# Where SyncE issues weight parts among its loads of keys, and which engine issues the copies of the new values

### What is the reference?

```python
# x is (B=32, S=32, 512); D=128, 32 query heads, 8 key/value heads, 64 pages of 32 tokens, 16 pages a row
q = rope(rmsnorm(x @ Wq.T)); k = rope(rmsnorm(x @ Wk.T)); v = x @ Wv.T
kc, vc = k_cache[block_table], v_cache[block_table]        # 512 old keys and values a row
k_all, v_all = concat([kc, k]), concat([vc, v])            # and the 32 new ones
scores = where(valid, q . k_all * SCALE, -1e30)
x = x + (softmax(scores) . v_all) @ Wo.T
x = x + conditional_mix(x)       # a 32x32 matrix per row
x = x + x @ (W + delta).T + b    # delta: a sum over 32 integer matrices of 512x512
x = x + adapter(x)               # low rank, one of 8 per row
```

### What was edited?

On SyncE's list, the weight parts that stood ahead of a round's keys (argument `landing`) move. Parts named `early` stand behind the keys of batch 0, the running sum and the integer matrix, and ahead of the keys of batch 1. Part 2 of the projection's weights, `late`, stands behind the keys of batch 2. The new values of all rounds but round 0 are issued by ScalarE, in a new function `load_values` called after the round's last copy; SyncE's own function keeps only the call for round 0 and loses its wait for `pv_done`. ScalarE's 16 issues of keys move from steps 0 to 4 (6, 4, 2, 2, 2) to steps 0 to 2 (6, 5, 5).

```diff
-KEYS_AT = {0: range(0, 6), 1: range(6, 10), 2: range(10, 12), 3: range(12, 14), 4: range(14, 16)}
+KEYS_AT = {0: range(0, 6), 1: range(6, 11), 2: range(11, 16)}
...
-            def load_round(m, i, kg, ki, store=True, load=True, landing=()):
+            def load_round(m, i, kg, ki, store=True, load=True, early=(), late=(), first=False):
...
                 if store:
                     store_stream(m - 3, i + (TILES - 3))
-                for load_part, g, part in landing:
-                    load_part(g, part)
                 if kg is not None:
                     load_keys(m - 1, kg, ki, 0)
                 if load:
                     load_stream(m - 2, i + (TILES - 2))
                 load_deltas(m - 1)
+                for load_part, g, part in early:
+                    load_part(g, part)
                 for b in range(1, 2) if kg is not None else ():
                     load_keys(m - 1, kg, ki, b)
...
                 for b in range(2, SP_B) if kg is not None else ():
                     load_keys(m - 1, kg, ki, b)
-                load_values(m - 1)
+                if first:
+                    load_values(0)
+                for load_part, g, part in late:
+                    load_part(g, part)
...
                 load_weights(g, 0)
-                load_round(g * TILES, 0, g - 1, TILES - 1, landing=((load_weights, g, 1), (load_weights, g, 2)))
-                load_round(g * TILES + 1, 1, g, 0, landing=((load_output_weights, g, 0),))
-                load_round(g * TILES + 2, 2, g, 1, landing=((load_output_weights, g, 1),))
+                load_round(g * TILES, 0, g - 1, TILES - 1, early=((load_weights, g, 1),), late=((load_weights, g, 2),))
+                load_round(g * TILES + 1, 1, g, 0, early=((load_output_weights, g, 0),))
+                load_round(g * TILES + 2, 2, g, 1, early=((load_output_weights, g, 1),))
...
+            def load_values(m):
+
+                act.wait_ge(s["v_sb"], m + 1)
+                act.wait_ge(s["pv_done"], m * PAIRS)
+                act.sem_inc(s["act_waits"], 1)
+                for b in range(BT):
+                    act.dma_start(v_new[0:S, b, :], v_nat[S * b:S * (b + 1), :]).then_inc(s["vnew_in"], 16)
...
                 take_outputs(n, 1)
+                if not last:
+                    load_values(n + 1)
```

More of the change, by code:

```diff
@@ L306, in load_values @@
                 sp.sem_inc(s["sync_waits"], 1)
-                if not (isinstance(m, int) and m == 0):
-                    sp.wait_ge(s["pv_done"], m * PAIRS)
-                    sp.sem_inc(s["sync_waits"], 1)
                 for b in range(BT):
@@ L314, in _ @@
             load_output_weights(0, 0)
-            load_round(1, 1, None, None, store=False, load=False)
+            load_round(1, 1, None, None, store=False, load=False, first=True)
             sp.wait_ge(s["stream_in"], 16)
             load_stream(0, 0, True)
-            load_round(2, 2, 0, 1, store=False, load=False, landing=((load_output_weights, 0, 1),))
+            load_round(2, 2, 0, 1, store=False, load=False, early=((load_output_weights, 0, 1),))
             with sp.Fori(3, TILES) as i:
@@ L332, in _ @@
                 load_keys(ROUNDS - 1, GROUPS - 1, TILES - 1, b)
-            load_values(ROUNDS - 1)
             sp.wait_ge(s["kn_psum"], ROUNDS)
```

### What does the profiler show before the change?

The page is one execution under the profiler, slowest core; times in us unless marked ns, Lnnn a source line. Parts: engine busy times, 40 slices in busy tenths (PEclk is TensorE's granted clock), DMA queues, the critical chain, the costliest instruction groups (busy, mean ns, idle before and its releaser), DMA issues.

```text
span 1523.7 us, 31475 instructions
## 1 busy us (share of the span) xinstructions
PE 1329.9 (87%) x7602; PEld 1058.8 (69%) x7602; DVE 794.2 (52%) x1522; ACT 638.6 (42%) x1723; POOL 685.8 (45%) x721
## 2 busy tenths in 40 slices
PE   3299999996798999996799899997698999999698
PEld 2177777774676877775577777776576777778565
DVE  7375555553464555554455455555356455555322
ACT  2254444443453444453343444445254344444211
POOL 4174555544244455555145554554055445555400
PEclk9599999998899999998899999999799999999899
DMA  5465665655556666555556555665556556655401
GB/s 206 154 196 163 168 166 163 163 154 168 159 159 163 169 166 163 150 165 173 143 142 172 164 162 159 167 162 153 161 155 182 155 152 165 164 164 147 137 35 55
DMA packets 361478, 238.63 MB, mean 157 GB/s; under 512 B 309761, under 2 KB 314497, under 8 KB 356002
## 3 DMA queue, kind: packets, MB, share of 16 engines
q1 hardware_dynamic: 265154, 154.46, 35.3%
q0 software_dynamic: 24832, 67.27, 15.6%
q10 hardware_dynamic: 71424, 16.28, 4.9%
HBM read 221.05 MB, written 14.68 MB: 155 GB/s over the span
## 4 chain that ended last, share of the span: by engine, by line
PE 66%; SPq 15%; issue 7%; DMA 5%; DVE 3%; ACT 2%; POOL 2%; ACTq 1%; POOLq 0%; DVEq 0%
PE psum L961 15%; PE psum L977 11%; SPq L225 11%; PE psum L946 7%; PE psum L912 5%; PE psum L913 5%; PE psum L914 5%; PE psum L1009 3%; PE psum L1011 3%; PE psum L1010 3%; DMA kT_sb<-kT 2%; PE psum L1021 2%; PE psum L1053 2%; PE psum L979 2%; SPq L221 2%
## 5 line engine op out<-in xcount | busy, mean ns | idle before, releaser
L404 POOL DMA_INDIRECT vv_sb<-v,rows_now_sb x512 | 565.2, 1104 | 228.2 <-issue 123.6
L516 ACT COPY pT_sb<-psum 128x640 f32<-128x640 f32 x256 | 177.1, 692 | 461.4 <-PE psum L946 445.9
L752 DVE CUSTOM_DVE_ANT_0 sc_sb<-psum,mask_sb 128x544 f32<-128x544 f32 x256 | 185.2, 724 | 318.2 <-PE psum L979 298.2
L977 PE MATMUL psum<-kT_sb,qT_sb 128*128 128x512 f32 x512 | 274.9, 619 | 65.5 <-DMA kT_sb<-kT 44.6
L961 PE MATMUL psum<-vv_sb,pT_sb 128*128 128x128 f32 x2048 | 282.2, 281 | 35.3 <-DMA v_new_sb<-v_nat_sb 34.3
L961 PEld LDWEIGHTS psum<-vv_sb,pT_sb 128*128 128x128 f32 x2048 | 252.7, 194 | 46.0 <-issue 36.0
L522 ACT ACTIVATE probs_sb<-sc_sb,bias_sb 128x544 f32<-128x544 f32 x256 | 192.9, 754 | 115.0 <-DVE bias_sb L752 113.1
L374 POOL TENSOR_SCALAR varr_sb<-ssq_sb 128x10 f32<-128x10 f32 x32 | 7.1, 223 | 475.9 <-ACT qrope_sb L475 475.8
L912 PE MATMUL psum<-w_hi_sb,x_hi_sb 128*128 128x512 f32 x384 | 163.1, 425 | 44.0 <-POOL w_lo_sb L389 19.4
L946 PE MATMUL psum<-ident_sb,probs_sb 128*128 128x128 f32 x1280 | 191.3, 281 | 0.0
L979 PEld LDWEIGHTS psum<-kT_new_sb,qT_sb 128*128 128x128 f32 x512 | 99.8, 195 | 127.1 <-issue 127.1
(11 more groups left out here) (116 smaller groups left out, 1713.8 us busy)
## 6 DMA issues: line engine op xcount, KB each, us to landing
kT_sb<-kT SPq DMA_DIRECT2D x1552, 32.0 KB
wq_in_sb<-wq SPq DMA_DIRECT2D x32, 1024.0 KB, 5.2
kT_sb<-kT ACTq DMA_DIRECT2D x496, 32.0 KB
stage_sb<-wqkv SPq DMA_DIRECT2D x10, 1024.0 KB, 5.9
x_in_sb<-xT SPq DMA_DIRECT2D x32, 256.0 KB
stage_sb<-wo SPq DMA_DIRECT2D x8, 1024.0 KB, 5.2
vv_sb<-v,rows_now_sb POOLq DMA_INDIRECT x512
acc_sb<-stream SPq DMA_DIRECT2D x32, 256.0 KB
```

Of the source, the lines that this page charges most:

```text
L404: po.indirect_dma_start(out=vv[:, b, c, :], out_offset=None, in_=t["v"], in_offset=bass.IndirectOffsetOnAxis(ap=rows_now[:, b, c:c + 1], a ...
L516: nc.scalar.copy(pT[:, j % 2, :], psum[:, 512 * PT:512 * PT + PCOLS]).then_inc(s["pt_sb"], 1)
L752: nc.vector.tensor_tensor_reduce(out=sc[:, i % 2, :], in0=psum[:, 512 * SC:512 * SC + KEYS], in1=mask[:, i // GH % 2, :], scale=-SCALE, sc ...
L977: mm(bank(SC).rearrange("p (j k) -> p j k", j=NPP), qT[:, h, b, :], kT[:, b, :, PSIZE * h:PSIZE * (h + 1)], start=True, stop=True)
```

### How fast was the old version?

| what | value |
|---|---|
| median of 3 runs | 1530.88 us (1527.88 to 1531.25) |
| the profiled execution | 1525.93 us |
| its span, first to last instruction | 1523.7 us |
| mean granted clock of TensorE, as a share of 2.4 GHz | 0.952 |
| TensorE matmuls busy | 1329.9 us, 87% |
| VectorE, ScalarE, GpSimd busy | 794.2, 638.6, 685.8 us |
| chain that ended last: TensorE, SyncE's queue, "issue", DMA | 66%, 15%, 7%, 5% |
| keys issued by SyncE, by ScalarE | 1552 and 496 DMAs of 32 KB |
| new values issued by SyncE | 128 DMAs of 32 KB |

### What did the forecast say?

Matmuls bound plain rounds; changes of group lose 109.7 us to late keys and values. 109.7 - 3 x 7.0 = 88.7, plus 2.8, is 91.5 us off 1525.93: 1434.4, plus 3.6 gives 1438 us; range 1424 to 1462.

### Did it help?

New time over old: 0.9395, so faster.

The changed kernel takes 1436.59 us (median of 4 runs, 1435.07 to 1438.58) against 1529.38 us before (4 runs, 1527.03 to 1531.25): ratio 0.9395 [0.9373, 0.9417], so 6.1% faster; 1438 was predicted. The profiled execution took 1438.58, its span is 1436.4 (before: 1523.7).

What follows compares the result with a forecast made beforehand.

Steps and rivals of the forecast that it cites:

- Keys of batch 0 ahead of part 1: SyncE's list: batch 0's keys arrive long before round 7, so TensorE's 10.27 us wait goes; 7 us of slack cover batch 2.
- SyncE in time removes the rest: After a change of group: with SyncE no longer late, the 5.5 us that round 9 loses go too.
- the 5.5 us of round 9: Round 9's excess over a plain round, 44.91 - 39.43, forecast to go with SyncE in time.
- The sum: All rounds: 109.7 less 3 x 7.0 that stay, plus 2.8 from rounds 1 and 2, saves 91.5 us.
- the 109.7 us: Excess over plain rounds in the four rounds around each of three changes of group, taken as within the change's reach.
- New values on ScalarE: End of each round: the 8.48 us values wait goes; the first exponential moves about 0.7 us, covered by 5.31 us idle.
- Three more issues in step 2: ScalarE, rounds 6 and 8: issues grow step 2 by 1.56 us, costing 1.05 us a round, twice a group.
- Free issues: Rival, ScalarE's step 2: added issues cost nothing, the 6 x 1.05 us don't come, 1432 us; chance 0.17.
- ScalarE as the bound of every round: Rival: the 0.7 us delay of the first exponential reaches TensorE in 31 rounds, 22 us more, 1460; chance 0.10.
- a weight wait in round 7: Rival: batches 1 and 2 or part 2 land too late, three waits, 27 us more, 1465; chance 0.07.
- a change without effect: Rival: keys late for the transfers' sake, not SyncE's order; 10.27 and 8.48 us stay three times, 1494; chance 0.02.
- values that come too late: Rival, every round: new values on ScalarE's queue land behind TensorE's third scores, from 1531 us up; chance 0.02.

Runs made afterwards that it cites:

- The third edit: ScalarE's keys at 6, 5, 5 instead of 6, 4, 2, 2, 2; alone in the kernel before 1525.66 us, the changed kernel without it 1452.16 us.
- both pieces in step 2: Changed kernel with weight pieces 0 and 1 both split in step 2: 1429.06 us; with ScalarE's keys also at 8, 6, 2: 1427.44 us.
- the second profile of the changed kernel: The changed kernel run once more, unaltered, beside the variant with part 2 right behind part 1: 1436.79 us, 0.9382 of the kernel before.
- the version without one: Kernel with pieces 0 and 1 in step 2 and keys 8, 6, 2, plus piece 3's low part moved behind `o_nat`: 1410.8 us, 0.9223.

### Why the prediction held, and where not

- **Keys of batch 0 ahead of part 1.** Right. SyncE's order alone shows no key wait at a round's start; batch 2 ends 2.1 us into round 7 (1.5 forecast), covered by slack as the next store, at 360.85, shows.
- **SyncE in time removes the rest.** This step failed in part. The prediction said of the 5.5 us of round 9 that they go with SyncE in time, and of the early keys only that what they give lies in round 9 and in round 8, without a size. With SyncE in time and ScalarE's keys as before, round 9 does keep only 0.51 us of its waits (it takes 41.32 us, for a slow start), but round 8 keeps 0.76 of its 0.96, and 16.5 us of key waits stand in all, some in rounds 6, 14 and 22, which had none. The sum took all of the 109.7 us as within reach and didn't ask for that price of SyncE's new order; that it came near was partly luck. The third edit was needed, and worth 11 to 15 us.
- **New values on ScalarE.** Right in mechanism: the first exponential moves by 0.8 us (0.7 forecast), idle time covers it, plain rounds stay at 39.43. The cover was misread, though: the 5.31 us of idle time hold the 2.95 us of ScalarE's key issues, so 1.98 were free behind them, and 1.37 are left. And SyncE's order alone frees the values too, so beside that order this edit gave only 1458.69 - 1452.16 = 6.5 us, with ranges that overlap. SyncE's order with the early keys but without this edit was not run, so that the edit is needed isn't shown.
- **Three more issues in step 2.** Right in mechanism and sign, off in size: 1.05 us a round forecast, 26.31 - 25.79 = 0.52 measured in step 5 and 42.38 - 41.74 = 0.64 at the round's end. The split moved by 16.19 - 14.98 = 1.21 us, not 1.56, as the issues followed each other more closely, the masked scores of step 3 by 0.83 instead of 1.3, the exponential behind them by 0.52 instead of 1.0. The row with 0.26 us of idle "issue" gave no measure of the slack further down.
- **Rounds 6 to 9** were forecast at 42.8, 39.7, 42.8, 39.4 us and measured 42.38, 39.75, 42.50, 39.48.
- **Slow starts.** A term that was missing. The sum set the full clock behind the waits. Rounds 15 and 17 start slowly behind pauses of 1.75 us, round 16 slows in the middle, behind a wait of 2.12 us for masked scores in step 5; rounds 14 to 17 cost 168.87 against 164.11 and 164.35 elsewhere: some 4.6 us.
- **The sum.** The span shrank by 1523.7 - 1436.4 = 87.3 us, with 91.5 forecast. Rounds 6 to 9, 14 to 17 and 22 to 25 gave 29.5 + 26.3 + 29.7 = 85.5 of the forecast 88.7, and rounds 10 to 13 another 1.3 (a key wait not counted); rounds 1 and 2 2.3 of 2.8; the head lost 0.8 and the end 1.0, which the sum had at nothing. That the median, 1436.59, came out so near 1438 is luck in part: it was put 3.6 us above the profiled execution and lay 2.0 below it, which outweighs the missed 4.2.
- **The rivals.** Free issues (1432) fall: three fewer issues in step 2 gain some 6 us, and three more cost 24. ScalarE as the bound of every round, a weight wait in round 7, a change without effect and values that come too late each are ruled out by the waits list and the plain rounds.

Not settled: why a pause of 1.75 us is followed by a slow start in all six cases with both pieces in step 2, but not in round 7 of the changed kernel's first profile, where the pause is 1.79. The program alone doesn't decide it: in the second profile of the changed kernel rounds 7 (2.07 us for the first scores, 40.99 in all) and 17 start slowly, and round 15 doesn't. That the pause is needed for it is supported by the version without one; what else decides was not tried apart.

### What carries over to other kernels?

Where a queue that issues in order holds a wait for a buffer, ask what stands behind it, and put ahead of it whatever doesn't need that buffer; the place of the one load that TensorE needs first decided most here (4.9 of 6.1%). Split a total of waits by place before giving it to one cause: the same line of the list held 3 waits of 10 us from one queue and 11 of about 1.3 from another. Ask too what a queue that is in time again will run beside: here SyncE's key issues fell beside ScalarE's last ones, and waits stood there that had not been. When the large waits are gone, look at the work that stands ahead of what the next stage needs (the low part ahead of `o_nat`): moving it gave 16 us.

### What did the runs show of the hardware?

A pause of TensorE of 1.75 us at a round's end was followed in many rounds, but not in all, by a start at the lower clock: first scores of up to 2.07 us instead of 1.12, and 1.3 us more for the round. With a pause of 0.37 us no such start is seen. DMA issues on ScalarE aren't free where a computation stands behind them, and their price isn't linear: three more delayed step 5 by 0.5 us, the next three by 1.7.
